# Flamingo block on one core: gate matrix as weights in four column groups, and the steps before it two earlier

**Profiler page.** One profiled execution on the slowest core, in us unless ns is written; L12 is line 12 of the kernel. 1 busy time (PEld: TensorE's weight loads), 2 busy tenths in 40 slices (PEclk: granted clock), 3 DMA queues, 4 the chain that ended last, 5 costly groups with the idle time before them and its releaser, 6 DMA issues.

```text
span 643.9 us, 10816 instructions
## 1 busy us (share of the span) xinstructions
PE 599.6 (93%) x3471; PEld 282.3 (44%) x3472; DVE 469.2 (73%) x736; ACT 386.8 (60%) x532; POOL 178.7 (28%) x196
## 2 busy tenths in 40 slices
PE   5999999999999999999999999999999944899996
PEld 3454454333333432342443243252243422799995
DVE  1798899868888769879868888967987864233332
ACT  1477988866666466766556766637666211466662
POOL 0888998000000034103007102006201122022232
PEclk9999999999999999999999999999999955999999
DMA  8700000000000000004100002200000998433330
GB/s 220 263 2 0 2 1 1 3 16 17 1 17 17 2 17 17 1 19 153 59 16 16 0 16 82 65 0 0 0 0 31 355 348 312 110 106 102 84 87 22
DMA packets 25416, 41.54 MB, mean 65 GB/s; under 512 B 3077, under 2 KB 11494, under 8 KB 25256
## 3 DMA queue, kind: packets, MB, share of 16 engines
q1 hardware_dynamic: 21646, 34.60, 16.6%
q0 software_dynamic: 2384, 6.31, 2.7%
q10 hardware_dynamic: 1354, 0.23, 0.2%
HBM read 20.89 MB, written 18.02 MB: 60 GB/s over the span
## 4 chain that ended last, share of the span: by engine, by line
PE 72%; DVE 12%; POOL 6%; issue 4%; ACT 3%; DMA 2%; DVEq 0%; SPq 0%; POOLq 0%; ACTq 0%
PE bank L794 22%; PE pairbank L780 16%; PE bank L982 6%; PE pairbank L991 6%; PE bank L812 3%; DVE region L1191 3%; DVE region L1196 3%; PE pairbank L726 3%; PE pairbank L727 3%; POOL region L500 3%; POOL rows L503 2%; PE pairbank L736 2%; PE pairbank L737 2%; ACT region L591 2%; PE bank L752 2%
## 5 line engine op out<-in xcount | busy, mean ns | idle before, releaser
L591 ACT ACTIVATE region<-pairbank,key_bias,sim_scale 128x1024 f32<-128x1024 f32 (+1 forms) x208 | 241.5, 1201 | 136.8 <-PE pairbank L780 121.0
L1191 DVE TENSOR_TENSOR region<-region 128x1024 f32<-128x1024 f32 (+1 forms) x176 | 219.9, 1250 | 35.4 <-ACT region L591 29.3
L794 PE MATMUL bank<-region,v 128*64 128x512 f32 (+1 forms) x832 | 201.9, 605 | 0.2
L780 PE MATMUL pairbank<-q_now,kT 64*128 64x512 f16 (+1 forms) x1248 | 154.8, 378 | 4.6 <-ACT region L591 4.3
L780 PEld LDWEIGHTS pairbank<-q_now,kT 64*128 64x128 f16 (+1 forms) x1248 | 51.9, 95 | 126.2 <-ACT region L591 60.0
L794 PEld LDWEIGHTS bank<-region,v 128*64 128x64 f32 (+1 forms) x832 | 50.3, 136 | 103.2 <-issue 99.9
L496 POOL TENSOR_TENSOR st_w<-st_w,minus_half 128x4 f32<-128x4 f32 x4 | 4.1, 1033 | 204.8 <-DVE st_w L1231 204.8
L1196 DVE RECIPROCAL region<-bank 128x512 f32<-128x512 f32 x15 | 50.3, 3350 | 0.0
L515 POOL DMA_INDIRECT tokens_by_expert<-rows,slot_i x16 | 17.4, 1091 | 104.3 <-DVE rows L1294 70.6
L982 PE MATMUL bank<-region 128*128 128x128 f32 x368 | 45.0, 275 | 1.2 <-DVE region L1413 0.6
L982 PEld LDWEIGHTS bank<-region 128*128 128x128 f32 x368 | 44.5, 192 | 2.7 <-issue 1.6
(11 more groups left out here) (215 smaller groups left out, 717.6 us busy)
## 6 DMA issues: line engine op xcount, KB each, us to landing
tokens_by_expert<-empty_rows SPq DMA_DIRECT2D x8, 1285.0 KB, 15.4
region<-tokens_by_expert SPq DMA_DIRECT2D x23, 257.0 KB, 2.7
q_now<-q_later SPq DMA_DIRECT2D x12, 256.0 KB, 2.2
rows<-in_x SPq DMA_DIRECT2D x4, 512.0 KB, 9.5
w_first<-in_L_ffn_W SPq DMA_DIRECT2D x1, 2048.0 KB, 13.0
q_later<-in_L_ffn_W SPq DMA_DIRECT2D x1, 2048.0 KB, 8.2
kT<-in_L_ffn_W SPq DMA_DIRECT2D x2, 1024.0 KB, 13.9
q_later<-in_L_ffn_W SPq DMA_DIRECT2D x1, 1024.0 KB, 5.0
```

The source lines that it names most:

```text
L591: act.activation(probs[k % NP][0:r, :], pairbank[k % 2][0:r, :], ACT.Exp, bias=key_bias[0:r, kt:kt + 1], scale=sim_scale[0:r, :]).then_inc ...
L780: last = pe.matmul(pairbank[k % 2][0:r, i * QB:(i + 1) * QB], kT[channels, pair, of_key, kt * P:kt * P + r], q_now[channels, 2 * pair + of ...
L794: last = pe.matmul(bank[pair % 2][i * D:(i + 1) * D, :], v[0:r, kt, h * D:(h + 1) * D], probs[k % NP][0:r, i * QB:(i + 1) * QB], start=(kt ...
L1191: dve.tensor_tensor(acc[0:r, :], acc[0:r, :], probs[k % NP][0:r, :], ALU.add).then_inc(psum_added, 1)
```

**Timings so far.**

- median of 3 runs: 649.56 us (646.88 to 652.24)
- the profiled execution: 646.05 us, span 643.9 us
- PE (TensorE matmul): 599.6 us busy, 93%
- PEld (weight load): 282.3 us, 44%
- DVE (VectorE): 469.2 us, 73%
- ACT (ScalarE): 386.8 us, 60%
- POOL (GpSimd): 178.7 us, 28%
- chain that ended last: PE 72%, DVE 12%, POOL 6%, issue 4%, ACT 3%, DMA 2%
- granted TensorE clock: 0.974 of full speed over the span; 1.00 from 262 to 290 us (loop), 0.50 from 524 to 536 us (last block alone)

**Computes.**

```python
def block(x, ctx, ...):              # x: 2048 tokens x 256, ctx: 1601 x 192
    x = x + tanh(g_xattn) * xattn(layernorm(x), ctx)   # 8 heads of 64, one null key
    x = x + tanh(g_ffn) * ffn(layernorm(x))
    return x

def ffn(x):                          # x: 2048 x 256, 8 experts
    wg_n = wg / max(norm(wg, axis=1), 1e-4)
    logits = (x @ w_red) @ wg_n.T    # 2048 x 8
    gates = softmax(logits)
    scores, idx = max(gates), argmax(gates)
    h = gelu(x @ W1[idx] + b1[idx])
    return (h @ W2[idx] + b2[idx]) * scores
```

**Patch.** The gate products swap their operands: `wgate` (128 x 8 for each half of the channels) is the weight, the turned x2 (128 channels x 128 tokens) is streamed, and each of the four token tiles writes its own 32 partitions of `bank[3]`, the order being channel half outside, tile inside. The logits then lie with experts on the partitions, so ScalarE copies them to `logitsT`, TensorE turns them, and VectorE reads the turned ones. In the loop the scaling of x1, the turning of x2, its copies and the gate products stand two steps earlier each; the new copy and the turning stand behind step 37, and `choose` stays behind step 39.

```diff
--- before.py
+++ after.py
@@ -214,6 +214,8 @@
 
         logit, lexp, tie = (by_tile(n) for n in ("logit", "lexp", "tie"))
         onehot, count, count_scan, slot_e = (by_expert(n) for n in ("onehot", "count", "count_scan", "slot_e"))
+        logitsT = sb("logitsT", [P, P])
+        LG = P // TQ
         lmax, score, tiemax, slot_f = (sb(n, [P, TQ]) for n in ("lmax", "score", "tiemax", "slot_f"))
         next_row = sb("next_row", [P, E])
         slot_i = sb("slot_i", [P, NT], U32)
@@ -263,6 +265,7 @@
             sem(n) for n in ("ep_stats", "ep_rstd", "ep_factor", "ep_scaled", "x1_ready", "ep2_stats", "ep2_rstd",
                              "ep2_factor", "xn2_ready"))
 
+        logits_kept, logits_turned = sem("logits_kept"), sem("logits_turned")
         x2_turned, x2T_ready, logits_done, logit_centred, logit_exp, onehot_ready, ranks_done, routed = (
             sem(n) for n in ("x2_turned", "x2T_ready", "logits_done", "logit_centred", "logit_exp",
                              "onehot_ready", "ranks_done", "routed"))
@@ -610,6 +613,10 @@
                 act.wait_ge(x2_turned, blk * 2 + (half + 1))
                 act.activation(x2T[half], bank[3][:, :], ACT.Copy).then_inc(x2T_ready, 1)
 
+            def keep_logits(blk):
+                act.wait_ge(logits_done, blk + 1)
+                act.activation(logitsT[:, :], bank[3][:, 0:P], ACT.Copy).then_inc(logits_kept, 1)
+
             def gate_exps(blk):
                 act.wait_ge(logit_centred, blk + 1)
                 act.activation(lexp, lexp, ACT.Exp).then_inc(logit_exp, 1)
@@ -618,10 +625,12 @@
 
                 if k in (16, 17):
                     scale_outputs(blk, range((k - 16) * 2, (k - 16) * 2 + 2))
-                if k in (28, 29):
-                    scale_x1(blk, range((k - 28) * 2, (k - 28) * 2 + 2))
-                if k in (34, 36):
-                    keep_x2T(blk, (k - 34) // 2)
+                if k in (26, 27):
+                    scale_x1(blk, range((k - 26) * 2, (k - 26) * 2 + 2))
+                if k in (32, 34):
+                    keep_x2T(blk, (k - 32) // 2)
+                if k == 37:
+                    keep_logits(blk)
                 if k == 41:
                     gate_exps(blk)
 
@@ -658,6 +667,7 @@
 
             scale_x1(NQB - 1, range(2))
             keep_x2T(NQB - 1, 0)
+            keep_logits(NQB - 1)
             gate_exps(NQB - 1)
 
 
@@ -828,12 +838,16 @@
 
             def logits(blk):
                 pe.wait_ge(x2T_ready, blk * 2 + 2)
-                for j in range(TQ):
-                    for c in range(CH):
+                for c in range(CH):
+                    for j in range(TQ):
                         at = (j % 2) * C + c * P
-                        last = pe.matmul(bank[3][:, j * E:(j + 1) * E], x2T[j // 2][:, at:at + P], wgate[:, c, :],
+                        last = pe.matmul(bank[3][j * LG:j * LG + E, 0:P], wgate[:, c, :], x2T[j // 2][:, at:at + P],
                                          start=(c == 0), stop=(c == CH - 1))
                 last.then_inc(logits_done, 1)
+
+            def turn_logits(blk):
+                pe.wait_ge(logits_kept, blk + 1)
+                pe.transpose(bank[3][:, P:2 * P], logitsT[:, :], ident[:, :]).then_inc(logits_turned, 1)
 
             def ranks(blk):
 
@@ -848,10 +862,12 @@
                     denominators(blk, PAIRS - 1, False)
                 if 6 <= k < 6 + TQ:
                     project_out(blk, k - 6)
-                if k in (31, 33):
-                    turn_x2(blk, (k - 31) // 2)
+                if k in (29, 31):
+                    turn_x2(blk, (k - 29) // 2)
+                if k == 35:
+                    logits(blk)
                 if k == 37:
-                    logits(blk)
+                    turn_logits(blk)
                 if k == 41:
                     ranks(blk)
 
@@ -962,6 +978,7 @@
             for half in range(2):
                 turn_x2(last, half)
             logits(last)
+            turn_logits(last)
             ranks(last)
 
 
@@ -1255,8 +1272,9 @@
 
 
             def choose(blk):
-                dve.wait_ge(logits_done, blk + 1)
-                route_link(dve.tensor_copy(logit, bank[3][:, 0:TE].rearrange("p (t e) -> p t e", t=TQ)), blk)
+                dve.wait_ge(logits_turned, blk + 1)
+                route_link(dve.tensor_copy(logit, bank[3][:, P:2 * P].rearrange("p (t l) -> p t l", t=TQ)[:, :, 0:E]),
+                           blk)
                 route_link(dve.tensor_reduce(lmax[:, :], logit, AX.X, ALU.max), blk)
                 lmax_all = lmax[:, :].unsqueeze(2).to_broadcast([P, TQ, E])
                 dve.tensor_tensor(lexp, logit, lmax_all, ALU.subtract).then_inc(logit_centred, 1)
```

**Forecast.** The prediction took TensorE's chain of waits to bound the query-block loop. Its terms, -2.8 for gate products, +3.0 for the wait and -0.9 for the last block, summed to -0.7 us: 649.0 us, between 645.5 and 653.0.

**Effect.** New time over old: 1.0036, so close to no change.

The changed kernel takes 649.84 us (median of 20 runs, 648.14 to 654.49); the kernel before takes 647.78 us over as many (646.22 to 652.24). The ratio is 1.0036, with a 95% interval of 1.0019 to 1.0053: 2.1 us slower (1.2 to 3.4 by the interval), where 0.7 us faster was forecast. Ratios and their intervals are estimated from the single executions of both kernels, so a ratio need not equal the quotient of the two medians. The profiled execution of after is one of its longest (654.49 us, span 652.3); the one of before took 646.05 us (span 643.9). So the traces show the causes well, but overstate the size of the difference: 8.4 us between the spans against 2.1 us between the medians.

What follows compares the result with a forecast made beforehand.

Steps and rivals of the forecast that it cites:

- Step 1: Query-block loop: gate products fall from 1.88 us to 0.8 plus a 0.15 turn, saving 2.8 us in three iterations.
- strongest way to a slower kernel: Loop and last block: column groups do not overlap, passes keep 117 ns, giving 654 us; slower by over 1%: 0.07.
- Step 2: Loop, exponentials 26 and 27: two scalings between push TensorE's second wait out by 1.0 us, 3.0 us in three iterations.
- Step 3: Loop, after TensorE's second wait: no term for the clock; the wait counted by length alone, 1.0 us an iteration.
- Step 4: Last block, at half clock: gate products fall from 3.58 to 1.6 us, copy and turn add 1.0, saving 0.9 us.

**Why the prediction was wrong.**

The forecast was 0.7 us faster, 649.0 us; measured was 2.1 us slower, 649.84 us. That the two times lie close is luck: the forecast started from a median of three runs, 649.56 us, and the kernel before has 647.78 us over twenty.

**The main cause.** Moving ScalarE's scaling of x1 two steps ahead made the kernel slower, by 4.5 us when it is done alone (652.09 us against 647.59), and in the changed kernel by 4.6 us (649.84 against 645.20 with the products swapped and the scaling left where it was), more than the 2.4 us that this other kernel gains on the one before (645.20 against 647.59). The early scaling costs in two ways: 2.4 us of waiting (three times 1.25 us instead of 0.44), and at the end of the wait TensorE's granted clock falls to 0.50 for over 3 us. With a dummy product put into the idle time, which leaves the wait for the exponential as long as it is, the clock stays at 1.00 and the time falls from 649.84 to 647.53 us; the intervals of the two ratios to before (1.0019 to 1.0053 and 0.9965 to 1.0012) do not meet.

**Step 1, the gate products in the loop: right.** The prediction had 0.8 us for the sixteen passes in four column groups and 0.15 for the turn, in place of 1.88 us, and 2.8 us saved in three iterations. The trace has 0.55 and 0.26 us, so 3.2 us saved. The products were put somewhat too high and the turn too low. That the four column groups would not overlap and every pass would keep its 117 ns, which the prediction named as its strongest way to a slower kernel, is ruled out by the 0.55 us. The Trainium skill, page "TensorEngine Tiling (Array Packing)", section "When to Use Tiling", recommends just this swap with four column tiles for a small streamed dimension; the trace agrees, 34 ns a pass instead of 117. No run separates the swap from the column groups.

**Step 2, the wait for ScalarE: right as far as it went.** The prediction said that two scalings between exponentials 26 and 27 would push TensorE's second wait from 0.44 us out by 1.0 us. It went to 1.25 us, by 0.81.

**Step 3, what a longer wait does to the clock: missing, and this is the step that failed.** The prediction priced the wait by its length alone. A price for the clock stood at nothing in its sum, without a reason given. Before the change TensorE was idle for 0.95 and 0.44 us there and the clock stayed at 1.00; with 0.94 and 1.25 us, and 0.82 us of work between, it fell to 0.50. In the trace of the changed kernel the work at the low clock took 1.4 to 1.7 us more in each iteration: in the first the eight value products took 3.53 us instead of 1.94. That is some 4.5 us in all (3.7 measured for the loop, plus 3.2 saved, less 2.4 waited). The median execution loses about half of that: 4.6 us against the kernel with the scaling left in place, less 2.4 us of waiting, is 2.2 us, and filling the idle time gave 2.3 us back. The likely reason is that the fall does not come each time, though only profiled executions show their falls one by one: the kernel with the early scaling alone shows the same 1.25 us wait in three iterations and a fall in two, and for the changed kernel the 20 executions have mean clocks from 0.974 down to 0.961, the three at 0.961 to 0.964 being among its four longest (653.6 to 654.0 us). The Trainium skill, page "TensorE: Matmul & The Clock Gate", section "Part 1: The HAM clock gate", describes a gate with two levels, 1.2 and 2.4 GHz, and says that the moment at which it opens varies from run to run. The granted clocks of 0.50 and 1.00 agree with the two levels. Why one iteration was spared no run here shows.

**Step 4, the last block: right on TensorE, wrong on the path.** The prediction took off 0.9 us there. TensorE and the hand-overs saved even more, 1.67 us (1.95 us from the first product to the copy of the logits, instead of 3.62). But the runs show none of it reaching the end. The logits lead to the scatter of the tokens, and the first FFN tile is loaded when the last scatter has landed. Before, from the end of the last value products, the last scatter's issue and the load of the tiles:

```profile
501.79 3.98 PE L794 MATMUL bank<-region,v 128*64 128x512 f32 x16
...
543.04 0.97 POOL L515 DMA_INDIRECT tokens_by_expert<-rows,slot_i  x1 [0.30 <-issue]
547.02 26.59 SPq L399 DMA_DIRECT2D region<-tokens_by_expert  x10
```

The same with the products swapped and the scaling left in its place:

```profile
498.00 3.98 PE L804 MATMUL bank<-region,v 128*64 128x512 f32 x16
...
537.58 0.97 POOL L518 DMA_INDIRECT tokens_by_expert<-rows,slot_i  x1 [0.31 <-issue]
543.70 28.68 SPq L402 DMA_DIRECT2D region<-tokens_by_expert  x10
```

Counted from the end of the value products the last scatter is issued at 37.3 us before and at 35.6 us with the swap, but the tiles are loaded at 41.3 and 41.7 us. The chain shows the scatter's transfer at 3.20 us before and at 5.33 us with the swap. The scatter shares the 16 DMA engines with the expert weights and the empty rows, and their busy share was 1.04 to 1.09 from 512 to 544 us in the changed kernel's trace. That an earlier scatter stands in that line longer is argued from this and not tested. That the saving is not worth its 1.67 us was shown by a run: with the old products kept in the last block alone the ratio to before was 0.9948 (0.9926 to 0.9969), no worse than the 0.9963 with the new ones; by the two intervals the old products cost at most 1.0 us more, an estimate. The rows of that run:

```profile
497.27 3.97 PE L803 MATMUL bank<-region,v 128*64 128x512 f32 x16
...
538.52 0.97 POOL L518 DMA_INDIRECT tokens_by_expert<-rows,slot_i  x1 [0.30 <-issue]
...
544.14 5.86 SPq L402 DMA_DIRECT2D region<-tokens_by_expert  x6
```

Counted alike the scatter was issued at 37.3 us and the load at 42.9, against 35.6 and 43.1 us with the new products on the same chip. Over all seven traces the issue lies between 34.6 and 37.3 us and the load between 41.3 and 43.1, and an earlier issue does not go with an earlier load.

**The first FFN tile.** Dummy products, here called fillers, are to keep TensorE's clock up before the FFN; they start when the tiles are chosen. In the trace of before and in that of the changed kernel:

```profile
543.00 5.49 PE L699 MATMUL pairbank<-v,ident 128*128 128x512 f32 x6 [7.24 <-DVE tile_row L1407]
...
549.74 0.45 PE L972 MATMUL bank<-ident,region 128*128 128x128 f32 x2 [1.25 <-DMA region<-tokens_by_expert]
```
```profile
547.68 4.29 PE L709 MATMUL pairbank<-v,ident 128*128 128x512 f32 x6 [7.23 <-DVE tile_row L1425]
...
556.47 0.69 PE L989 MATMUL bank<-ident,region 128*128 128x128 f32 x2 [4.50 <-DMA region<-tokens_by_expert]
```

In the changed kernel the choice is earlier, the fillers are shorter (4.29 us instead of 5.49, as part of them ran at the full clock) and the tile isn't earlier, so they end 4.5 us before it instead of 1.25, and the first FFN tile is worked on at half clock:

```profile
556.00:560.00 4.00, 2.96 (x13) 2.60 (x14) 0.42 (x1) 0.00 (x0) 0.00 (x0) 0.50 0.84 223
```

The FFN stage, from its first turn to the end, took 94.2 us in the trace of before and 95.8 us in that of the changed kernel. This is no sure effect of the change: of the seven traces only that of before has its first tile at the full clock, and with the old products kept in the last block, where the fillers ended 3.20 us before the tile, it was at half clock too. How much of this the median execution pays stays open: with more fillers the first tile's products ran at the low clock just the same in the profiled execution, and the ratio didn't settle it. So does the exact split of the 2.4 us gained with the scaling left in place, for which the loop's trace alone would give 3.2.

**The sums.** By the medians: -2.4 us for the swap and the moved turns, +4.5 us for the early scaling alone, +2.1 us; measured +2.1. That this comes out to the tenth is luck, as the intervals allow 1.0 to 3.8 us for the first and 1.7 to 4.9 us for the second. Against the forecast's own terms: -2.8 us for the gate products in the loop was -3.2, +3.0 for the wait was +2.4, -0.9 for the last block was not seen, and some 2.2 us for the clock were missing. By the two traces: +3.7 us in the loop, +0.4 us until the first tile, +1.7 us in the FFN, and 2.6 us ahead of the loop's first scores (108.6 against 111.2 us), where the kernels do the same: 8.4 us, the difference of the spans.

**What to carry to other kernels.**

A wait on TensorE has two prices: its length, and the clock of what comes after it. Where an engine off the path hands over at a point at which TensorE already waits, work put in front of that hand-over can cost more than its own length: here 1.1 us of it cost 1.5 us an iteration (a third of 4.6), while the same work two steps later left the wait at 0.44 us and the clock at 1.00. Look at the places where the trace shows TensorE idle before moving anything ahead. And a saving in front of a transfer counts only if the transfer would then land earlier: compare the issue and the landing, counted from one common point, in more than two traces, as the time of the load alone moved by 1.8 us among seven of them.

**What the runs showed of the hardware that was not expected.**

- At two short waits of 0.94 and 1.25 us with 0.82 us of work between them the granted clock went from 1.00 to 0.50, for over 3 us in the changed kernel's first iteration and for some 6.8 us in that of the kernel with the early scaling alone; waits of 0.95 and 0.44 us at the same place did not. The long pair did it in five of the six iterations of the two profiled executions that had it.
- One fp32 product of 512 columns (1.12 us) put into the longer wait kept the clock at 1.00 in all three iterations, and the kernel that does this extra work is 2.3 us faster than the one without.
- Sixteen passes of 128 columns with 8-column weights in four column groups took 0.55 us at the full clock by the chain of waits, 34 ns each (0.62 us in the timeline), and 1.04 us in the timeline at the low one.
